# First norm and first query split taken batch by batch, and one transfer in place of three for each quarter of the stacked rows, in a four-layer attention and FFN kernel on one Trainium2 core

## Chip, cores and metric

The kernel runs on one core of a Trainium2 chip. Its time is the device time of one execution in microseconds; every number here is in microseconds unless it says ns. The kernel before takes 559.2 (median of three runs, 559.19 to 560.18).

## What is computed

The reference is a stack of four layers on `x` of shape (2, 256, 128), two batches of 256 tokens, each layer an attention and then an FFN. The first layer is the one that matters here. Cut to it:

```python
h = layernorm(x)                           # first norm, per token, no weights in it
q = h.reshape(2, 256, 16, 8)               # 16 heads of 8
k = v = ctx.reshape(2, 512, 16, 8)         # the context is key and value at once
p = softmax(einsum('bqhd,bkhd->bhqk', q, k) / sqrt(128))
x = x + einsum('bhqk,bkhd->bqhd', p, v).reshape(2, 256, 128) @ w_out.T + b_out
...                                        # FFN of 8 experts, then three more layers
```

The second layer's attention has the same form with projected keys, values and queries, and goes through the same code as "phase 1" (`a == 1`); the first layer's is "phase 0".

## The kernel before

The program is written by hand for each of the five engines: TensorE (PE, with PEld for its weight loads), VectorE (DVE), ScalarE (ACT), GpSimd (POOL) and SyncE (SP), which issues every DMA. Each engine runs its own list in order, and semaphores tie the lists together. Nothing but the written order and the waits decides when a thing runs.

**Scores in bf16 with fp32 accuracy.** A key or query in fp32 is split by `split_rows` on DVE into three bf16 parts (a copy, a subtraction, a copy, a subtraction, a copy). A score is then the product of 72 stacked rows: three blocks of 24 rows (`PROWS` = 3 parts times 8 values of a head). In `Kst` each of the three blocks is the same 24 rows, in `Qst` the blocks are the 24 rows that start at part 0, 1 and 2. With 12 rows for the subtracted maximum (`MAXR`) the contraction is over 84 rows.

**How the rows are stacked.** SP stores the parts in DRAM (`store_keys`: 3 transfers; `store_queries`: 5, since parts 0 and 1 are stored twice) and loads them back onto the partitions they belong to (`load_keys`, `load_queries`). A load is made per quarter, which is four heads, and in a quarter per block: 3 transfers of 24 rows each for the keys (24 rows of 4 KB, 96 KB) and 3 for the queries (24 rows of 2 KB, 48 KB). So a batch takes 12 key loads and 12 query loads. Each quarter has a semaphore (`k_loaded00` is batch 0, quarter 0), and each batch one for its stores (`k_stored0`).

**Order on SP.** `x`, the context of batch 0 (`ctxT`), the constants, the context of batch 1; then stores and loads of batch 0, `onesel`, the context in natural order for the values (`CTXN`, in a part of `PR`), stores and loads of batch 1, then all the weights of layers 0 and 1. The same four functions come again in phase 1, with the stores of keys, the loads of keys, and so on per batch.

**The attention loop.** `attention_cross` on PE has steps 0 to 11. A group is four heads of a batch: groups 0 to 3 are batch 0, groups 4 to 7 batch 1. In step s, PE makes the eight score blocks whose maxima are taken (`max_block`, group s, one bank each, two banks in turn), the exponent's scores of group s-2 (`scores_half`, 8 slots), and the product with the values of group s-3. In steps 0 to 2 it also has fillers (`Kparts` times `identb`, results unused). DVE reduces each block to its maximum (`max_bank`); POOL splits the maxima of a group into three parts (`split_max`, five small operations), PE turns them (`turn_max`, slot 4 of the next step), and ACT copies them into the rows of `Qst` and does the exponents. `max_block` waits at its first block of a group for the quarter's keys and queries:

```python
                if u == 0:
                    pe.wait_ge(S[f"k_loaded{b}{h0 // 4}"], 16 * NPART * (a + 1))
                    pe.wait_ge(S[f"q_loaded{b}{h0 // 4}"], 16 * NPART * (a + 1))
```

**Before the loop.** DVE takes the statistics of all four tiles of `x`, splits the keys of batch 0, normalises all four tiles, splits the queries of batch 0, the keys of batch 1, the queries of batch 1, and adds the bias `bo0`. PE turns the normalised tiles (into banks 0 and 7) between `keep_busy` matmuls, whose results nothing reads. POOL makes the reciprocal deviations and masks, waits for `CTXN`, copies it into `Vaug`, fills `onebv`, and only then begins `split_max(0)`. ACT fills the `selrow` rows of `Kst` with eight copies and waits for `setup_pool` (the copy into `Vaug`) before the loop.

Of the kernel before, what the change touches and what calls it, by code (L numbers as in the profile page):

```python
# [28 lines left out]
ALU = mybir.AluOpType  # L29
# [58 lines left out]
def mega_kernel(nc, d, out_dram):  # L88

    ctx = ExitStack()  # L90
    with ctx:
# [85 lines left out]
        CTXN = PR[:, 0:1024].rearrange("p (k n) -> p k n", k=KT)  # L177
# [41 lines left out]
        names = """ld_const ld_x ld_ctxT ld_ctxT1 ld_ctx ld_cols ld_rows sel_ready ld_onesel ld_zero rows_zero ld_wa ld_wb ld_fc1 ld_fc2  # L219
# [54 lines left out]
        NORMS = [(0, 0), (1, 0), (2, 0), (1, 1), (2, 1), (3, 0), (3, 1)] + [(k, 0) for k in range(4, 10)] + [(10, 0), (10, 1)]  # L274
# [6 lines left out]

        TURNS = [n for n in NORMS if n[0] not in (6, 8)]

# [82 lines left out]
        def _(sp):  # L366
# [86 lines left out]
        def _(pool):  # L453
# [21 lines left out]
            def rstd_after(k, b=0, tiles=slice(0, NT)):  # L475
# [10 lines left out]
            rstd_of(0)  # L486
# [10 lines left out]
            def split_max(a):  # L497

                for g in range(G):
# [13 lines left out]
            split_max(0)  # L513
# [35 lines left out]
        def _(act):  # L549
# [132 lines left out]
            act.wait_ge(s.setup_pool, 3)  # L682
# [134 lines left out]
        def _(dve):  # L817
# [121 lines left out]
            def attention(a):  # L939
# [3 lines left out]
                for step in range(G + 4):  # L943
# [183 lines left out]
            def hidden_input(n):  # L1127

                b, e = divmod(n, E)
                if n % E == 0:  # L1130
                    dve.wait_ge(s.lnT_ready, TURNS.index((2, b)))
# [432 lines left out]
        def _(pe):  # L1564
# [31 lines left out]
            def logits0(b, to):  # L1596

                pe.wait_ge(s.lnT_ready, TURNS.index((1, b)))
# [5 lines left out]
            def queries1(b, to):  # L1604

                pe.wait_ge(s.lnT_ready, TURNS.index((3, b)))
# [103 lines left out]
            def attention_cross(a):  # L1710

                for step in range(G + 4):
                    for slot in range(8):
# [22 lines left out]
                        if a == 1 and step == 0 and slot == 6:  # L1736
                            queries1(1, bank(5))
                        if a == 1 and step == 2 and slot == 0:
# [113 lines left out]
            def logits3(b):  # L1852

                pe.wait_ge(s.lnT_ready, TURNS.index((10, b)))
# [5 lines left out]
            def unit3_up(n):  # L1860

                b, e = divmod(n, E)
                pe.wait_ge(s.lnT_ready, TURNS.index((10, b)))
# [107 lines left out]
            def values3(n0, n1):  # L1971

                for n in range(n0, n1):
                    if n == 0:
                        pe.wait_ge(s.bv_ready, 2)
                        pe.wait_ge(s.rstd_ready, 2)
# [122 lines left out]
            pe.wait_ge(s.lnT_ready, 7)  # L2099
# [75 lines left out]
            pe.wait_ge(s.lnT_ready, 8)  # L2175
# [77 lines left out]
            pe.wait_ge(s.lnT_ready, 9)  # L2253
# [9 lines left out]
            pe.wait_ge(s.lnT_ready, 10)  # L2263
# [127 lines left out]
```

## Time and profile before

| what | value |
|---|---|
| median of three runs (lowest, highest) | 559.2 (559.19, 560.18) |
| span of the profiled execution | 557.4 |
| share of the span busy: PE, DVE, ACT, POOL | 90%, 64%, 56%, 11% |
| mean granted TensorE clock, share of full speed | 0.966 |
| chain that ended last, shares: PE, DVE, ACT, issue, DMA, SP's queue | 75%, 10%, 5%, 4%, 2%, 2% |
| DMA issues: keys onto `Kst`, queries onto `Qst` | 48 of 96 KB, 48 of 48 KB |

The span runs from the first to the last instruction of the profiled execution; the time of a run is 1.8 longer than that (559.2 against 557.4), which is what lies around the instructions. "Busy" counts only compute instructions. The "chain" is followed back from the last instruction, at each step to what released it; "SPq" in it is SP issuing a DMA. In the windows, "DMA share" is the mean busy share of the core's 16 DMA engines, so that 0.75 is twelve of them busy all the time. [...]

### The profile page before, as it was taken

The numbers are of one execution on the slowest core, as the hardware profiler recorded it, in microseconds if no ns is written. First come the engines' busy times: TensorE is split into PE (matmuls) and PEld (weight loads), VectorE is DVE, ScalarE is ACT, GpSimd is POOL, SyncE is SP. The second block draws the span as 40 slices with busy tenths as digits, with TensorE's granted clock in tenths as the row PEclk, the third lists the DMA queues.
The fourth block names the chain that finished last, engine by engine and source line by source line (L and its number), as shares of the span: only waits on it lengthen the run. The fifth ranks groups of instructions, "written<-read, shape, count | busy, mean of one in ns | idle before, by whom it ended". The sixth has DMA issues, their size and how long they took to land.

```text
span 557.4 us, 9259 instructions
## 1 busy us (share of the span) xinstructions
PE 503.7 (90%) x3340; PEld 308.6 (55%) x3344; DVE 354.4 (64%) x922; ACT 312.1 (56%) x537; POOL 62.5 (11%) x161
## 2 busy tenths in 40 slices
PE   5889998999979998898887699999999868988997
PEld 2334456999924444445553234555557545556987
DVE  6767746565888772496336656787773486554664
ACT  6447786463326776148357289788783043555331
POOL 4021120100011110000270000000001230000000
PEclk9889999999989999899998799999999987999999
DMA  4669301034224000000000000000000500000000
GB/s 142 198 183 405 123 4 34 2 86 132 76 74 149 1 1 1 2 0 1 1 0 1 1 0 1 1 1 2 1 2 0 228 0 1 1 2 1 2 11 10
DMA packets 11612, 26.17 MB, mean 47 GB/s; under 512 B 2128, under 2 KB 6864, under 8 KB 10928
## 3 DMA queue, kind: packets, MB, share of 16 engines
q1 hardware_dynamic: 11568, 25.59, 13.9%
q8 instruction: 27, 0.44, 0.3%
q14 instruction: 17, 0.14, 0.1%
HBM read 22.44 MB, written 3.15 MB: 46 GB/s over the span
## 4 chain that ended last, share of the span: by engine, by line
PE 75%; DVE 10%; ACT 5%; issue 4%; DMA 2%; SPq 2%; POOL 1%; DVEq 0%; ACTq 0%; POOLq 0%
PE ps L1903 6%; PE ps L1914 6%; PE ps L1929 5%; PE ps L2020 5%; PE ps L2008 5%; PE ps L1707 5%; PE ps L1791 5%; PE ps L1869 4%; PE ps L1689 4%; DVE mxs L924 3%; PE ps L1979 2%; PE ps L1881 2%; PE ps L2167 2%; PE ps L1989 2%; PE ps L1718 1%
## 5 line engine op out<-in xcount | busy, mean ns | idle before, releaser
L924 DVE TENSOR_REDUCE mxs<-ps 128x1 f32<-128x512 f32 x128 | 81.8, 682 | 23.9 <-PE ps L1707 22.5
L614 ACT ACTIVATE PR<-ps 128x1024 f32<-128x1024 f32 x80 | 77.4, 977 | 34.9 <-PE ps L1689 17.4
L1031 DVE TENSOR_REDUCE nm<-ps 128x1 f32<-128x512 f32 x64 | 41.1, 684 | 25.0 <-PE ps L1903 25.0
L1707 PE MATMUL ps<-Kst,Qst 84*128 84x512 bf16 x128 | 49.8, 398 | 6.3 <-DVE mxs L924 3.4
L655 ACT COPY PR<-ps 128x512 f32<-128x512 f32 x64 | 37.9, 596 | 16.9 <-PE ps L1914 16.9
L663 ACT ACTIVATE Qst<-ps,nm 128x512 f32<-128x512 f32 x64 | 45.5, 710 | 1.5 <-DVE nm L1031 1.3
L1689 PE MATMUL ps<-Qst,Kst 84*128 84x256 bf16 x256 | 45.8, 273 | 0.1
L1914 PEld LDWEIGHTS ps<-const_t,Qst 128*128 128x128 f32 x256 | 27.4, 140 | 24.3 <-DVE Qst L1014 11.8
L692 ACT ACTIVATE PR<-ps,cols_t 128x256 f32<-128x256 f32 x64 | 26.5, 471 | 23.4 <-PE ps L2008 23.0
L623 ACT COPY Qst<-ps 12x1024 bf16<-12x1024 bf16 x24 | 24.0, 999 | 27.6 <-PE ps L1764 27.6
L1903 PE MATMUL ps<-VX,FC 64*128 64x512 f32 x128 | 36.1, 641 | 0.1
L1914 PE MATMUL ps<-const_t,Qst 128*128 128x128 f32 x256 | 35.4, 280 | 0.9 <-ACT PR L655 0.9
L1791 PE MATMUL ps<-PR,VX 128*9 128x256 f32 x512 | 33.5, 380 | 0.0
L2020 PEld LDWEIGHTS ps<-FC,PR 128*128 128x128 f32 x256 | 30.9, 192 | 0.8
L1707 PEld LDWEIGHTS ps<-Kst,Qst 84*128 84x128 bf16 x128 | 12.7, 100 | 33.6 <-DVE mxs L924 22.6
L1689 PEld LDWEIGHTS ps<-Qst,Kst 84*128 84x128 bf16 x256 | 23.3, 97 | 14.4 <-issue 2.3
L2008 PE MATMUL ps<-parts,FC 128*128 128x256 f32 x128 | 30.4, 381 | 0.9 <-DVE scr L974 0.8
L1869 PE MATMUL ps<-scr,FC 128*128 128x256 f32 x128 | 30.6, 382 | 0.6 <-DVE scr L974 0.6
L2020 PE MATMUL ps<-FC,PR 128*128 128x128 f32 x256 | 31.0, 275 | 0.0
L1929 PE MATMUL ps<-PR,Kst 128*64 128x256 f32 x256 | 30.9, 385 | 0.0
L1014 DVE TENSOR_SCALAR Qst<-Qst,rsum 128x512 f32<-128x512 f32 x64 | 28.3, 484 | 1.1
L1989 PE MATMUL ps<-ctxT,const_t 128*128 128x512 f32 x48 | 23.6, 640 | 5.7 <-DMA const_t<-in_const 5.7
(369 smaller groups left out, 883.5 us busy)
## 6 DMA issues: line engine op xcount, KB each, us to landing
Kst<-k_rows SPq DMA_DIRECT2D x48, 96.0 KB
FC<-in_fc SPq DMA_DIRECT2D x2, 2048.0 KB, 12.0
Qst<-q_rows SPq DMA_DIRECT2D x48, 48.0 KB
FC<-in_w SPq DMA_DIRECT2D x1, 2048.0 KB, 8.7
k_rows<-REP SPq DMA_DIRECT2D x12, 128.0 KB, 2.2
REP<-in_w SPq DMA_DIRECT2D x1, 1536.0 KB, 6.8
q_rows<-REP SPq DMA_DIRECT2D x20, 64.0 KB, 2.0
FC<-in_w2e SPq DMA_DIRECT2D x1, 1024.0 KB, 10.8
```

The source lines that it names most:

```text
L614: act.activation(PRg[:, g % 2, u * 1024:u * 1024 + width], bank(3 + 2 * (n % 2), 2)[:, 0:width], ACT.Exp, scale=scale).then_inc(s.p_ready, 1)
L663: act.activation(P3[:, i % 8, :], bank(S_BANKS[n % 2][half]), ACT.Exp, bias=nm3[:, i % 8:i % 8 + 1], accum_out=sum3[:, i % 16:i % 16 + 1]) ...
L924: i = dve.tensor_reduce(m[:, u // 4, u % 4:u % 4 + 1], bank(n % 2), AX_X, ALU.max)
L1689: i = pe.matmul(bank(3 + 2 * (n % 2), 2)[:, k * SQ:(k + 1) * SQ], Kst[0:ROWS_A, b, h0 + u, k * P:(k + 1) * P], Qst[0:ROWS_A, b, h0 + u, :] ...
L1707: pe.matmul(bank(n % 2), Qst[0:ROWS_A, b, h, q0:q0 + P], Kst[0:ROWS_A, b, h, :], start=True, stop=True).then_inc(s.smax_ready, 1)
L1791: i = pe.matmul(o[32 * c:32 * c + HD + 1, :], Vaug[:, 4 * b + k, h0 + c, 0:HD + 1], pr[:, c * 1024 + k * SQ:c * 1024 + (k + 1) * SQ], star ...
L1869: i = pe.matmul(bank(2 * (n % 2) + c // 2)[:, c % 2 * SQ:(c % 2 + 1) * SQ], w13[:, e, c * P:(c + 1) * P], lnT[:, b * SQ:(b + 1) * SQ], sta ...
L1903: pe.matmul(bank(S_BANKS[n % 2][half]), Q3[d0:d0 + DH3, r, q0:q0 + P], K3[d0:d0 + DH3, r, b * SK:(b + 1) * SK], start=True, stop=True)\
L1914: ins = pe.transpose(bank(T_BANKS[half])[:, k * P:(k + 1) * P], P3[:, i % 8, k * P:(k + 1) * P], ident)
L1929: pv = pe.matmul(bank(O_BANKS[g % 2])[DH3 * c:DH3 * (c + 1), r * SQ:(r + 1) * SQ], V3[:, 4 * b + k, DH3 * (h0 + 2 * r + c):DH3 * (h0 + 2 * ...
L2008: i = pe.matmul(bank(2 * (n % 2) + c // 2)[:, c % 2 * SQ:(c % 2 + 1) * SQ], fc1[:, n % E, c * P:(c + 1) * P], hdT[:, n % 3, :], start=True ...
L2020: i = pe.matmul(bank(4 + n % 2)[:, j * P:(j + 1) * P], actT[:, n % 2, c, j * P:(j + 1) * P], fc2[:, n % E, c, :], start=(c == 0), stop=(c ...
```

## The change

1. `x` is loaded in two halves, and the statistics, the reciprocal deviation, the normalisation and the turning are done per batch. Batch 0's run first; the key split of batch 0 is opened up so that the normalisation stands between its operations.
2. The queries of batch 1 are not split before the loop. ACT copies them from bank 7 to `lnT` after its eight `selrow` copies (new semaphore `q0_copied`), and DVE splits them after the first block of step 2. The bias is added in step 3.
3. The stacked rows of a quarter come in one transfer of 72 rows where there were three of 24, for keys and for queries, in both phases. The source pattern has the three blocks as its outermost dimension (with step 0 for the keys, which are the same rows three times).
4. SP stores the queries of batch 0 ahead of any key load.
5. POOL splits the maxima of groups 0 and 1 before it waits for the context and copies it into `Vaug`; `onebv` is filled after all of phase 0's splits. The context lies in `scr` now, since the exponents may write `PR` by then. ACT no longer waits for `setup_pool`.
6. PE has 7 `keep_busy` matmuls (of two passes each) where there were 2 and 8, between the turning of batch 0 and that of batch 1.

The rest of the diff (`rows_copied`, other wait counts) renumbers waits.

```diff
-        CTXN = PR[:, 0:1024].rearrange("p (k n) -> p k n", k=KT)
+        CTXN = scr[:, T:3 * T].rearrange("p (k n) -> p k n", k=KT)
...
                 for q in range(q0, q1):
-                    for a in range(NPART):
-                        sp.dma_start(Kst[MAXR + PROWS * a:MAXR + PROWS * (a + 1), b, 4 * q:4 * q + 4, :],
-                                     Kscr[b, :, 4 * q:4 * q + 4, :]).then_inc(S[f"k_loaded{b}{q}"], 16)
+                    rows = bass.AP(Kscr.tensor, Kscr[b, 0:1, 4 * q:4 * q + 4, :].offset,
+                                   [[0, NPART], [H * SK, PROWS], [1, 4 * SK]])
+                    sp.dma_start(Kst[MAXR:ROWS_A, b, 4 * q:4 * q + 4, :], rows)\
+                        .then_inc(S[f"k_loaded{b}{q}"], 16)
...
                 for q in range(q0, q1):
-                    for a in range(NPART):
-                        sp.dma_start(Qst[MAXR + PROWS * a:MAXR + PROWS * (a + 1), b, 4 * q:4 * q + 4, :],
-                                     Qscr[b, HD * a:HD * a + PROWS, 4 * q:4 * q + 4, :])\
-                            .then_inc(S[f"q_loaded{b}{q}"], 16)
-
-            sp.dma_start(x[:, :, :], d["x"]).then_inc(s.ld_x, 16)
+                    rows = bass.AP(Qscr.tensor, Qscr[b, 0:1, 4 * q:4 * q + 4, :].offset,
+                                   [[HD * H * SQ, NPART], [H * SQ, PROWS], [1, 4 * SQ]])
+                    sp.dma_start(Qst[MAXR:ROWS_A, b, 4 * q:4 * q + 4, :], rows)\
+                        .then_inc(S[f"q_loaded{b}{q}"], 16)
+
+            sp.dma_start(x[:, 0:2, :], d["x"][:, 0:2, :]).then_inc(s.ld_x, 16)
             sp.dma_start(ctxT[:, 0:SK], d["ctxT"][:, 0:SK]).then_inc(s.ld_ctxT, 16)
             sp.dma_start(const_t[:, :], d["const"]).then_inc(s.ld_const, 16)
+            sp.dma_start(x[:, 2:4, :], d["x"][:, 2:4, :]).then_inc(s.ld_x1, 16)
             sp.dma_start(ctxT[:, SK:NK], d["ctxT"][:, SK:NK]).then_inc(s.ld_ctxT1, 16)
             store_keys(0, 0)
-            load_keys(0, 0, 0, 1)
             store_queries(0, 0)
-            load_keys(0, 0, 1, 2)
+            load_keys(0, 0, 0, 2)
...
-            rstd_of(0)
+            for b in range(B):
+                rstd_of(0, b, of_batch(b))
...
-            pool.wait_ge(s.ld_ctx, 16)
-            pool.tensor_copy(Vaug[:, :, :, 0:HD], CTXN.rearrange("p k (h c) -> p k h c", h=H))\
-                .then_inc(s.setup_pool, 1)
-            link(pool.memset(onebv[:, :], 0.0))
-            for part in range(NPART):
-                link(pool.memset(onebv[32 * part:32 * part + 1, :], 1.0))
...
-            split_max(0)
+            split_max(0, 0, 2)
+            pool.wait_ge(s.ld_ctx, 16)
+            pool.tensor_copy(Vaug[:, :, :, 0:HD], CTXN.rearrange("p k (h c) -> p k h c", h=H))\
+                .then_inc(s.setup_pool, 1)
+            split_max(0, 2, G)
+            link(pool.memset(onebv[:, :], 0.0))
+            for part in range(NPART):
+                link(pool.memset(onebv[32 * part:32 * part + 1, :], 1.0))
...
-            act.wait_ge(s.setup_pool, 3)
+            act.wait_ge(s.xn_turned, 2)
+            act.copy(lnT[:, 0:SQ], bank(7)[:, 0:SQ]).then_inc(s.q0_copied, 1)
             attention(0)
...
+                        if a == 0 and step == 2 and part == 0:
+                            dve.wait_ge(s.q0_copied, 1)
+                            split_rows(Qparts[:, :, SQ:T], lnT[:, 0:SQ], rest[:, 0:SQ], None, 'q_split')
+                        if a == 0 and step == 3 and part == 0:
+                            add_row(C["bo0"])
...
-            variances(0)
+            batch_variances(0)
             dve.wait_ge(s.ld_ctxT, 16)
-            split_rows(Kparts[:, :, 0:SK], ctxT[:, 0:SK], rest[:, 0:SK], None, 'k_split')
-            normalised(0)
-            for b in range(B):
-                if b:
-                    dve.wait_ge(s.ld_ctxT1, 16)
-                    split_rows(Kparts[:, :, SK:NK], ctxT[:, SK:NK], rest[:, 0:SK], None, 'k_split')
-                dve.wait_ge(s.xn_turned, 1)
-                split_rows(Qparts[:, :, b * SQ:(b + 1) * SQ], bank(7 * b)[:, 0:SQ], rest[:, 0:SQ], None,
-                           'q_split')
-            add_row(C["bo0"])
+            keys = ctxT[:, 0:SK]
+            signal(dve.tensor_copy(Kparts[:, 0, 0:SK], keys), 'k_split')
+            link(dve.tensor_tensor(rest[:, 0:SK], keys, Kparts[:, 0, 0:SK], ALU.subtract))
+            batch_normalised(0, 0)
...
+            dve.wait_ge(s.xn_turned, 1)
+            split_rows(Qparts[:, :, 0:SQ], bank(0)[:, 0:SQ], rest[:, 0:SQ], None, 'q_split')
+            dve.wait_ge(s.ld_x1, 16)
+            batch_variances(1)
+            dve.wait_ge(s.ld_ctxT1, 16)
+            split_rows(Kparts[:, :, SK:NK], ctxT[:, SK:NK], rest[:, 0:SK], None, 'k_split')
+            batch_normalised(0, 1)
...
-                    pe.wait_ge(S[f"k_loaded{b}{h0 // 4}"], 16 * NPART * (a + 1))
-                    pe.wait_ge(S[f"q_loaded{b}{h0 // 4}"], 16 * NPART * (a + 1))
+                    pe.wait_ge(S[f"k_loaded{b}{h0 // 4}"], 16 * (a + 1))
+                    pe.wait_ge(S[f"q_loaded{b}{h0 // 4}"], 16 * (a + 1))
...
             pe.wait_ge(s.ld_const, 16)
+            turn_rows(0, 0, bank(0))
             pe.wait_ge(s.ld_ctxT, 16)
-            keep_busy(2, 7)
-            pe.wait_ge(s.xn_ready, 1)
-            for t in range(NT):
-                i = pe.transpose(bank(7 * (t // 2))[:, (t % 2) * P:(t % 2 + 1) * P], xn[:, t, :], ident)
-            i.then_inc(s.xn_turned, 1)
-            keep_busy(8, 6)
+            keep_busy(7, 6)
+            turn_rows(0, 1, bank(7))
```

**Where the lists differ.** First SP's list in phase 0, from the first key load of batch 0 on. In the kernel before:

```order
5 L372 DMA k_rows<-REP 16x8x512 [waits k_split] x3
6 L380 DMA Kst<-k_rows 24x2048 [waits k_stored0]
7 L380 DMA Kst<-k_rows 24x2048 x2
8 L388 DMA q_rows<-REP 16x8x256 [waits q_split]
...
13 L380 DMA Kst<-k_rows 24x2048 [waits k_stored0]
14 L380 DMA Kst<-k_rows 24x2048 x2
15 L396 DMA Qst<-q_rows 24x1024 [waits q_stored0]
16 L396 DMA Qst<-q_rows 24x1024 x5
17 L380 DMA Kst<-k_rows 24x2048 [waits k_stored0]
18 L380 DMA Kst<-k_rows 24x2048 x5
```

and in the changed kernel:

```order
11 L395 DMA q_rows<-REP 16x8x256 [waits q_split]
12 L387 DMA Kst<-k_rows 72x1x2048 [waits k_stored0]
13 L387 DMA Kst<-k_rows 72x1x2048
14 L404 DMA Qst<-q_rows 72x1x1024 [waits q_stored0]
15 L404 DMA Qst<-q_rows 72x1x1024
16 L387 DMA Kst<-k_rows 72x1x2048 [waits k_stored0]
17 L387 DMA Kst<-k_rows 72x1x2048
18 L404 DMA Qst<-q_rows 72x1x1024 [waits q_stored0]
19 L404 DMA Qst<-q_rows 72x1x1024
```

The 24 loads of batch 0 are 8 now, and the first of them stands behind the five stores of the queries. The rest of SP's list keeps its order. Next DVE's list around step 2, in the changed kernel (in the kernel before, the reductions run on, and the split stands ahead of the first of them):

```order
29 L934 TENSOR_REDUCE mxs<-ps 128x1 [waits smax_ready] x16
30 L934 TENSOR_REDUCE mxs<-ps 128x1 [waits smax_ready,m_ready]
31 L911 CAST REP<-scr 128x256 [waits q0_copied]
32 L907 TENSOR_TENSOR rest<-scr,REP 128x256 [waits q_split]
33 L915 CAST REP<-rest 128x256 [waits dve_done]
34 L916 TENSOR_TENSOR rest<-rest,REP 128x256 [waits q_split]
35 L917 CAST REP<-rest 128x256 [waits dve_done]
36 L934 TENSOR_REDUCE mxs<-ps 128x1 [waits smax_ready,q_split]
```

So the stores of batch 1's queries, and on SP all loads of batch 1 behind them, now follow the first reduction of step 2.

## Rows read from the trace of the kernel before

**Rows 1.** Chain of waits, 13 to 31: start, length, what.

```profile
13.44 2.01 DMA q_rows<-REP
15.49 0.36 SPq L396
...
23.22 4.05 DMA PR<-in_ctx
27.32 1.04 POOL VX L492
...
30.87 0.28 PE ps L1764 x2
```

**Rows 2.** Timeline of PE: start, length, line, out<-in, count, idle before.

```profile
5.71 3.78 PE L1989 MATMUL ps<-ctxT,const_t 128*128 128x512 f32 x4 [5.71 <-DMA const_t<-in_const]
10.14 7.30 PE L1989 MATMUL ps<-ctxT,const_t 128*128 128x512 f32 x16
18.77 0.59 PE L1707 MATMUL ps<-Kst,Qst 84*128 84x512 bf16 x2 [1.33 <-DMA Qst<-q_rows]
...
34.72 0.38 PE L1707 MATMUL ps<-Kst,Qst 84*128 84x512 bf16 x1
...
47.60 0.38 PE L1707 MATMUL ps<-Kst,Qst 84*128 84x512 bf16 x1
...
153.47 0.60 PE L1707 MATMUL ps<-Kst,Qst 84*128 84x512 bf16 x2
```

**Rows 3.** Groups of instructions by line, 0 to 60: count, busy, mean ns, idle before.

```profile
L924 DVE TENSOR_REDUCE mxs<-ps 128x1 f32<-128x512 f32 x48 | 30.7, 684 | 11.4 <-PE ps L1707 10.9
```

**Rows 4.** Timeline of DVE, first norm and query split, phase 1's first maxima.

```profile
7.51 1.20 DVE L862 TENSOR_SCALAR xn<-x,mv,rstd 128x128 f32<-128x128 f32 x4
10.39 0.42 DVE L901 CAST REP<-ps 128x256 bf16<-128x256 f32 x1 [1.68 <-PE ps L1996]
...
12.09 0.29 DVE L907 CAST REP<-rest 128x256 bf16<-128x256 f32 x1
...
154.79 1.85 DVE L924 TENSOR_REDUCE mxs<-ps 128x1 f32<-128x512 f32 x3
```

**Rows 5.** Timeline of SP's queue: start, length, line, transfer, count.

```profile
9.73 1.16 SPq L380 DMA_DIRECT2D Kst<-k_rows  x3
10.94 3.10 SPq L388 DMA_DIRECT2D q_rows<-REP  x5
...
120.42 4.79 SPq L380 DMA_DIRECT2D Kst<-k_rows  x12
128.46 2.95 SPq L372 DMA_DIRECT2D k_rows<-REP  x3
133.14 4.80 SPq L380 DMA_DIRECT2D Kst<-k_rows  x12
140.31 3.10 SPq L388 DMA_DIRECT2D q_rows<-REP  x5
144.84 4.78 SPq L396 DMA_DIRECT2D Qst<-q_rows  x12
```

**Rows 6.** Windows, SP alone: window, its length, PEclk, DMA share, GB/s.

```profile
26.00:27.00 1.00, 1.00 0.99 351
...
31.00:34.50 3.50, 0.52 0.75 185
...
45.00:46.00 1.00, 1.00 1.11 459
...
135.00:136.00 1.00, 1.00 0.76 209
136.00:137.00 1.00, 1.00 0.69 189
137.00:138.00 1.00, 1.00 0.78 184
...
149.00:150.00 1.00, 1.00 0.46 135
```

More of the change, by code:

```diff
@@ L216, in bankb @@
             return ps[:, b, :].bitcast(BF16)
-        names = """ld_const ld_x ld_ctxT ld_ctxT1 ld_ctx ld_cols ld_rows sel_ready ld_onesel ld_zero rows_zero ld_wa ld_wb ld_fc1 ld_fc2
+        names = """q0_copied ld_const ld_x ld_x1 ld_ctxT ld_ctxT1 ld_ctx ld_cols ld_rows sel_ready ld_onesel ld_zero rows_zero ld_wa ld_wb ld_fc1 ld_fc2
             ld_w12 ld_w3s ld_b12 ld_w2 ld_wd ld_w3 ld_idx ld_w13 ld_w2e
@@ L272, in mega_kernel @@
         NUNIT = B * E
-        NORMS = [(0, 0), (1, 0), (2, 0), (1, 1), (2, 1), (3, 0), (3, 1)] + [(k, 0) for k in range(4, 10)] + [(10, 0), (10, 1)]
+        NORMS = [(0, 0), (0, 1), (1, 0), (2, 0), (1, 1), (2, 1), (3, 0), (3, 1)] + [(k, 0) for k in range(4, 10)] + [(10, 0), (10, 1)]
         def norm(k, b=0):
@@ L282, in mega_kernel, with rows_copied @@
         TURNS = [n for n in NORMS if n[0] not in (6, 8)]
+        TURNED_OUT = [n for n in TURNS if n[0] != 0]
+        def rows_copied(k, b=0):
+            return TURNED_OUT.index((k, b)) + 1
         def of_batch(b):
@@ L490, in _, with split_max @@
             pool.tensor_copy(maskb[:, 1, :], C["mask_t"]).then_inc(s.masks_ready, 1)
-            pool.wait_ge(s.ld_ctx, 16)
-            pool.tensor_copy(Vaug[:, :, :, 0:HD], CTXN.rearrange("p k (h c) -> p k h c", h=H))\
-                .then_inc(s.setup_pool, 1)
-            link(pool.memset(onebv[:, :], 0.0))
-            for part in range(NPART):
-                link(pool.memset(onebv[32 * part:32 * part + 1, :], 1.0))
-            def split_max(a):
-                for g in range(G):
+            def split_max(a, g0=0, g1=G):
+                for g in range(g0, g1):
                     m = mxs[:, g % 2, :, :]
@@ L1130, in hidden_input @@
                 if n % E == 0:
-                    dve.wait_ge(s.lnT_ready, TURNS.index((2, b)))
+                    dve.wait_ge(s.lnT_ready, rows_copied(2, b))
                 if n >= 3:
@@ L1140, in _ @@
             dve.wait_ge(s.ld_x, 16)
-            variances(0)
+            batch_variances(0)
             dve.wait_ge(s.ld_ctxT, 16)
-            split_rows(Kparts[:, :, 0:SK], ctxT[:, 0:SK], rest[:, 0:SK], None, 'k_split')
-            normalised(0)
-            for b in range(B):
-                if b:
-                    dve.wait_ge(s.ld_ctxT1, 16)
-                    split_rows(Kparts[:, :, SK:NK], ctxT[:, SK:NK], rest[:, 0:SK], None, 'k_split')
-                dve.wait_ge(s.xn_turned, 1)
-                split_rows(Qparts[:, :, b * SQ:(b + 1) * SQ], bank(7 * b)[:, 0:SQ], rest[:, 0:SQ], None,
-                           'q_split')
-            add_row(C["bo0"])
+            keys = ctxT[:, 0:SK]
+            signal(dve.tensor_copy(Kparts[:, 0, 0:SK], keys), 'k_split')
+            link(dve.tensor_tensor(rest[:, 0:SK], keys, Kparts[:, 0, 0:SK], ALU.subtract))
+            batch_normalised(0, 0)
+            signal(dve.tensor_copy(Kparts[:, 1, 0:SK], rest[:, 0:SK]), 'k_split')
+            link(dve.tensor_tensor(rest[:, 0:SK], rest[:, 0:SK], Kparts[:, 1, 0:SK], ALU.subtract))
+            signal(dve.tensor_copy(Kparts[:, 2, 0:SK], rest[:, 0:SK]), 'k_split')
+            dve.wait_ge(s.xn_turned, 1)
[5 more added lines that the diff above has]
+            batch_normalised(0, 1)
             attention(0)
@@ L1596, in logits0 @@
             def logits0(b, to):
-                pe.wait_ge(s.lnT_ready, TURNS.index((1, b)))
+                pe.wait_ge(s.lnT_ready, rows_copied(1, b))
                 for j in range(2):
@@ L1604, in queries1 @@
             def queries1(b, to):
-                pe.wait_ge(s.lnT_ready, TURNS.index((3, b)))
+                pe.wait_ge(s.lnT_ready, rows_copied(3, b))
                 pe.matmul(to[:, 0:SQ], WB["wq1"], lnT[:, b * SQ:(b + 1) * SQ], start=True, stop=True)\
@@ L1737, in attention_cross @@
                             queries1(1, bank(5))
+                        if a == 0 and step == 2 and slot == 0:
+                            pe.wait_ge(s.q0_copied, 1)
                         if a == 1 and step == 2 and slot == 0:
@@ L1852, in logits3 @@
             def logits3(b):
-                pe.wait_ge(s.lnT_ready, TURNS.index((10, b)))
+                pe.wait_ge(s.lnT_ready, rows_copied(10, b))
                 for t in (2 * b, 2 * b + 1):
@@ L1862, in unit3_up @@
                 b, e = divmod(n, E)
-                pe.wait_ge(s.lnT_ready, TURNS.index((10, b)))
+                pe.wait_ge(s.lnT_ready, rows_copied(10, b))
                 for c in range(4):
@@ L1975, in values3 @@
                         pe.wait_ge(s.bv_ready, 2)
-                        pe.wait_ge(s.rstd_ready, 2)
+                        pe.wait_ge(s.rstd_ready, norm(1) + 1)
                     if n >= 3:
@@ L2098, in _ @@
             turn_xn(4)
-            pe.wait_ge(s.lnT_ready, 7)
+            pe.wait_ge(s.lnT_ready, rows_copied(4))
             pe.wait_ge(s.ld_wd, 16)
@@ L2174, in _ @@
             turn_xn(5)
-            pe.wait_ge(s.lnT_ready, 8)
+            pe.wait_ge(s.lnT_ready, rows_copied(5))
             pe.matmul(bank(1), WD["wq2"], lnT[:, :], start=True, stop=True).then_inc(s.q2_ready, 1)
@@ L2252, in _ @@
             turn_xn(7)
-            pe.wait_ge(s.lnT_ready, 9)
+            pe.wait_ge(s.lnT_ready, rows_copied(7))
             pe.wait_ge(s.v3_act, 16)
@@ L2262, in _ @@
             turn_xn(9)
-            pe.wait_ge(s.lnT_ready, 10)
+            pe.wait_ge(s.lnT_ready, rows_copied(9))
             for pair in range(2):
```

## Prediction

> **What bounds the kernel now.** I read the chain of waits first, since it says what sets the pace in the stretch that is changed. From 13.44 to 30.87 it is almost free of compute: the last store of the queries of batch 0 lands, SP issues one load after another from 15.49 on, the context for the values goes out at 23.22 as the last of them, POOL copies it at 27.32, and only behind that does it split the first maxima, which PE turns at 30.87 [rows 1]. PE's timeline says what that costs: the first score block stands at 18.77, where PE waited for the queries' rows, the first of step 2 at 34.72, the first of step 4 at 47.60, and phase 1 begins at 153.47 [rows 2]. So steps 0 and 1 took 15.95. By DVE's reductions they need less: 48 of them have a mean of 684 ns [rows 3], and three that run back to back fill 1.85 [rows 4], so 16 take about 10.6 where nothing else holds them. The missing 5.3 are the wait for POOL and a slow clock behind each wait (below). The aim of the change is this stretch, at most 18.77 + 15.95 = 34.72 long. Everything behind it is bound by PE.
>
> **Ordering and norms.** DVE's normalisation of four tiles took 1.20 and its first query operation started at 10.39, after 1.68 of waiting for PE [rows 4]. Per batch, half of the 1.20 goes and so does the wait, since two turnings run while DVE finishes the keys: the query split starts at about 8.6, 1.8 earlier. SP needs 3.10 for the five query stores [rows 5], 0.62 each, so they run from 9.1 to 12.2, and the last lands 1.4 later, at 13.6 (now it was issued by 14.04 and landed at 15.45). The key loads, now behind them, start at 12.25. POOL's copy and fill leave the path: its first split needs only the maxima. ACT's copy of bank 7 costs nothing, as ACT has no work before the first turned maxima. The 7 `keep_busy` hold PE until about 16: four passes took 3.78 when PE started, sixteen later ones 7.30 [rows 2], so 14 take 3.8 + 10 x 0.46 = 8.4 behind a turning that ends at 7.6. That is before any row arrives (below), so it costs nothing.
>
> **Moved to DVE's middle.** The query split of batch 1 ran from 10.39 to 12.38 in its twin [rows 4], 2.0, some 1.8 from SBUF. In steps 2 and 3 PE takes 12.88 for 16 blocks, 0.80 each [rows 2], against 0.65 to 0.7 of DVE, and it is two banks ahead of DVE, so the split is hidden in part: I take 0.8 of it as exposed (bounds 0 and 1.8). The bias in step 3 (one operation of the same kind as a key subtraction) falls into the same lead: 0. Behind the split, on SP, wait the stores of batch 1's queries and all of its loads.
>
> **The loads.** This is the term that decides. In windows where only weights move, in 128 rows, the DMA share is 1.11 and 459 GB/s flow; in those where keys are loaded in 24 rows each, it stays at 0.69 to 0.78 with 184 to 209 GB/s [rows 6]. That is twelve engines of sixteen. (Query loads, at 0.46 and 135 GB/s, are held by SP's issuing instead: twelve in 4.78 [rows 5].) It fits a transfer that is dealt out to as many engines as divide its number of rows: 16 for 128 rows, 12 for 24. In the new transfer the source has three blocks outermost and 24 rows within. Dealt out by its outermost dimension it keeps **three** engines busy, and always the same three if the count starts at the first. The rows cannot show this case itself, only the pattern. [...]
>
> Price per engine: weights in long rows give 459 / 17.8 = 26 GB/s; the window with the context, 4 KB rows on all sixteen, gives 351 / 15.8 = 22; the key loads 197 / 11.9 = 17 [rows 6]. The last row is the nearest in kind, but there twelve engines crowd onto 24 partitions, which I guess is what slows them; three engines would write 24 partitions apart. So I take 24, between the first two, and keep 26 and 17 as ends. A quarter of keys is 3 x 96 KB = 295 thousand bytes, at 72 GB/s **4.1**; of queries 2.05. From issue to first byte and from last byte to semaphore I add 1.7 (the store of 64 KB took 2.01 after its issue, of which 0.2 is data [rows 1]).
>
> *Phase 0, batch 0.* The three engines get K0, K1, Q0, Q1, K2, K3, Q2, Q3. Q0 is there at 12.25 + 1.7 + 4.1 + 4.1 + 2.05 = 24.2, where it was 18.77. PE has been idle for 8 then; after the shorter wait before 31 its clock fell to 0.52 for 3.5 [rows 6], where fillers and blocks make a pair of blocks 2.1 long and not 1.3, which loses 1.3. So steps 0 and 1 take 12.0 and end at 36.2. Q2 comes at 24.2 + 2.05 + 8.2 + 2.05 = 36.5, and step 2 starts there: **+1.8** against 34.72. The whole gain of the reordering is spent.
>
> *Batch 1.* Steps 2 and 3 take 12.9 as now [rows 2], with the exposed split **+0.8**, so PE is at step 4 at 50.2. The split ends at 39.4, the fifth store is issued by 41.2, and Q of the first quarter lies behind four K on the engines: 41.2 + 1.7 + 16.4 + 2.05 = 61.35. PE stands still for **11.1**. The clock behind that costs another **1.7** (3.5 of PE-bound work at half speed). Later quarters follow 2.05 apart against 6.4 a step. The context lands near 39 and POOL copies it before the maxima of step 2 are ready: 0. The weights, behind these loads on three engines, come some 20 after 67; the first FFN wants them behind step 11, over 40 after step 4: 0.
>
> *Phase 1*, by the clock of before [rows 5]. Keys of batch 0 are issued at 120.42 and occupy the engines to 137.8 (now their issue ends at 125.2). The stores of batch 1's keys, issued from 128.46, end behind them at 139.4; its loads follow to 156.8, then the query stores, landed at 158.2, then Q0 at 158.2 + 1.7 + 2.05 = 162.0. PE asks at 153.47 and DVE's first maximum was at 154.79 [rows 2, 4], which would be 162.4 now: **+7.5**, and 1.3 for the clock: **+8.8**. Batch 1's queries are in time.
>
> **Sum**: 1.8 + 0.8 + 11.1 + 1.7 + 8.8 = 24.2 on a span of 557.4, so 581.6, and with the 1.8 around it 583.4; the median of 559.2 has the same distance to the span. I forecast **583**. At 26 GB/s the terms are 0.7 + 0.8 + 9.7 + 1.7 + 6.0 = 18.9 (578), at 17 they are 10.5 + 0.8 + 18.3 + 1.7 + 21.9 = 53 (612). The likeliest case's own range is 574 to 604. A difference under 0.2%, 1.1 us, can't be told from none.
>
> **Rivals.**
> *Spread as before (faster).* The transfer is cut up so that twelve or more engines carry it, by its 72 rows in the destination. For it: the destination's rows are the same partitions, and the hardware need not deal by the source. Against it: the 0.69 to 0.78 for 24 rows, which shows that rows are dealt by a divisor and not evenly [rows 6]. Then Q0 lands at 16.5, about when PE is done with the fillers; steps 0 and 1 take 10.6 with up to 1.3 for the clock, POOL has its split ready long before slot 4 of step 1, and step 2 starts at 27.8, 6.9 earlier. Less 0.8 for the split: 6.1, or **553**. Batch 1 is on time (loaded by 40.8, wanted at 41.5), phase 1 doesn't wait for loads either way. The point where it turns: with six engines a key quarter takes 2.05, step 2 starts about 3 earlier and nothing stalls; with five or fewer batch 1's loads begin to hold step 4.
> *Three slow engines.* The 17 GB/s belong to these rows and not to the crowding: **612**, the end worked out above. For it: they are the same 4 KB rows onto the same partitions. Against: 22 to 26 elsewhere.
> *Three engines, all hidden.* The waits at step 4 and in phase 1 would have to vanish, and only the first +1.8 would be left: **561**. Against: 16.4 of transfer in front of the first queries of batch 1, and 9 between the issue and step 4.
>
> **Chances.** Three engines with 24 GB/s or near: 0.77. Spread as before: 0.16. Slow: 0.05. Hidden: 0.02. The second is faster, the others slower, but a few hundredths of the hidden case and of a half-good spread may end within 0.2%: same 0.03, slower 0.81. Leaving out the fast case and the tails together would leave out more than 2 in 10, so the range has to reach both: 552 to 604.
>
> **What would show it.** In the profile of the changed kernel: a DMA share near 0.19 (3 of 16) in windows between 15 and 36, with some 70 GB/s; the first score block at 24 and not at 16.5; a wait of PE of about 11 at the first block of step 4, put down to the DMA of queries; another of 8 or so where phase 1 starts; SP's queue waiting long for `k_rows`. The reordering is right if POOL's first split starts as soon as the maxima are there and the turn of step 1 waits for nothing, whatever the loads do. The prediction is wrong if the share stays at 0.7 or above during key loads; then everything after "The loads" falls and the first rival holds. If the share is 0.19 but the rate is 50 GB/s, only the size was off.

## The result and the profile after

The changed kernel takes **588.1** (median of four runs, 587.49 to 589.5) against 559.2 before: a ratio of 1.052 (95% interval 1.050 to 1.055), 28.9 more. The span went from 557.4 to 585.8, the mean granted clock from 0.966 to 0.941. Ratios here and below compare fast runs alone: of all executions one was slow, the highest of run 5 (570.24).

PE's timeline of the changed kernel, the rows that answer to [rows 2]; L1726 is the score block:

```profile
25.37 1.01 PE L1726 MATMUL ps<-Kst,Qst 84*128 84x512 bf16 x2 [9.38 <-DMA Qst<-q_rows]
...
37.27 0.38 PE L1726 MATMUL ps<-Kst,Qst 84*128 84x512 bf16 x1
...
41.01 0.39 PE L1726 MATMUL ps<-Kst,Qst 84*128 84x512 bf16 x1 [1.83 <-DVE mxs L934]
...
62.14 0.58 PE L1726 MATMUL ps<-Kst,Qst 84*128 84x512 bf16 x1 [8.07 <-issue]
...
181.46 1.01 PE L1726 MATMUL ps<-Kst,Qst 84*128 84x512 bf16 x2 [9.81 <-DMA Qst<-q_rows]
```

The first block waits for the rows of the queries until 25.37; step 2 starts at 37.27, 2.55 later than before; step 4 starts at 62.14, 14.5 later; phase 1 starts at 181.46, 28.0 later. The group of these blocks on the profile's page says what PE waited for most (9.38 and 9.81 make the 19.2):

```profile
L1726 PE MATMUL ps<-Kst,Qst 84*128 84x512 bf16 x128 | 52.3, 420 | 33.8 <-DMA Qst<-q_rows 19.2
```

Windows of the changed kernel, the DMA queues alone, beside [rows 6] (window, its length, PEclk, DMA share, GB/s; PEclk is the granted TensorE clock, 1.00 at full speed):

```profile
18.00:21.00 3.00, 0.60 0.17 70
21.00:24.00 3.00, 0.50 0.19 78
24.00:27.00 3.00, 0.50 0.20 78
...
50.00:56.00 6.00, 1.00 0.19 79
...
172.00:175.00 3.00, 1.00 0.20 81
```

A share of 0.19 is three of sixteen engines; 78 GB/s over three are 26 each. It stays at 0.19 while several loads are under way, so they are the same three. SP's queue, beside [rows 5] (start, length, line, transfer, count):

```profile
12.13 1.62 SPq L387 DMA_DIRECT2D Kst<-k_rows  x2
13.80 1.42 SPq L404 DMA_DIRECT2D Qst<-q_rows  x2
15.27 5.59 SPq L387 DMA_DIRECT2D Kst<-k_rows  x2
20.91 4.06 SPq L404 DMA_DIRECT2D Qst<-q_rows  x2
25.01 3.56 SPq L418 DMA_DIRECT2D onesel<-in_onesel  x1
...
38.67 3.08 SPq L395 DMA_DIRECT2D q_rows<-REP  x5
41.80 2.96 SPq L387 DMA_DIRECT2D Kst<-k_rows  x4
44.81 12.18 SPq L404 DMA_DIRECT2D Qst<-q_rows  x4
...
157.50 2.95 SPq L387 DMA_DIRECT2D Kst<-k_rows  x4
160.51 7.38 SPq L395 DMA_DIRECT2D q_rows<-REP  x5
176.69 2.99 SPq L404 DMA_DIRECT2D Qst<-q_rows  x4
```

Even the issuing is held up: four transfers of queries took SP 12.18 to issue at 44.81 and 2.99 at 176.69, when nothing was in front of them.

The trace also holds the moments at which the semaphore of each transfer rose. For the first query load of batch 0, issued at 13.80, there are four: 14.91, and then 24.89, 24.98 and 25.13. A quarter's three loads of 24 rows in the kernel before have 39, which is 13 each. So there is one early rise and then three here, twelve there, which are the engines that the shares of 0.19 and 0.69 to 0.78 give. The first query load of batch 1 has its last rise at 62.05, and PE goes on at 62.14. The profile puts that wait of 8.07 down to "issue", which means that it shows no releaser; by the landing it is the wait for the rows.

The clock, in windows of PE (busy, count, PEclk, share, GB/s):

```profile
36.00:42.00 6.00, 4.17 (x23) 1.00 0.32 107
42.00:46.00 4.00, 4.00 (x16) 0.57 0.21 57
62.00:68.00 6.00, 5.86 (x31) 0.50 1.07 285
68.00:72.00 4.00, 3.95 (x30) 0.77 1.00 359
181.00:186.00 5.00, 4.32 (x11) 0.51 0.52 155
```

Behind each stop of PE (1.83 at 41.01, 8.07 at 62.14, 9.81 at 181.46) the clock is low, 0.57, 0.50 and 0.51 in the windows above, where [rows 2] had PE at work.

### The profile page after: what moved, and what is told of

Read it like the earlier page. It is cut to its first block, busy times and chain, and to the rows that moved or that the text cites. A ratio compares the mean times of both kernels' runs of the same rounds, so it can differ in the third digit from the quotient of the medians.

```text
span 585.8 us, 9189 instructions
## 1 busy us (share of the span) xinstructions
PE 505.6 (86%) x3334; PEld 309.3 (53%) x3338; DVE 355.1 (61%) x922; ACT 312.3 (53%) x538; POOL 64.9 (11%) x163
## 4 chain that ended last, share of the span: by engine, by line
PE 68%; DVE 11%; DMA 6%; issue 6%; ACT 5%; SPq 2%; POOL 2%; DVEq 0%; ACTq 0%; POOLq 0%
PE ps L1726 6%; PE ps L1924 5%; PE ps L1935 5%; PE ps L1950 5%; PE ps L1812 5%; PE ps L1708 4%; PE ps L1890 4%; PE ps L2026 3%; DVE mxs L934 3%; PE ps L2038 3%; DMA Qst<-q_rows 3%; PE ps L1737 2%; PE ps L2000 2%; PE ps L1902 2%; PE ps L2185 2%
## 5 line engine op out<-in xcount | busy, mean ns | idle before, releaser
L1726 PE MATMUL ps<-Kst,Qst 84*128 84x512 bf16 x128 | 52.3, 420 | 33.8 <-DMA Qst<-q_rows 19.2
L1708 PE MATMUL ps<-Qst,Kst 84*128 84x256 bf16 x256 | 47.8, 282 | 0.1
L1726 PEld LDWEIGHTS ps<-Kst,Qst 84*128 84x128 bf16 x128 | 12.9, 102 | 60.1 <-issue 34.1
L478 POOL TENSOR_SCALAR ve<-mv 128x2 f32<-128x2 f32 (+1 forms) x13 | 3.3, 252 | 234.4 <-DVE mv L855 89.4
```

What stands on the lines that cost most here:

```text
L1708: i = pe.matmul(bank(3 + 2 * (n % 2), 2)[:, k * SQ:(k + 1) * SQ], Kst[0:ROWS_A, b, h0 + u, k * P:(k + 1) * P], Qst[0:ROWS_A, b, h0 + u, :] ...
L1726: pe.matmul(bank(n % 2), Qst[0:ROWS_A, b, h, q0:q0 + P], Kst[0:ROWS_A, b, h, :], start=True, stop=True).then_inc(s.smax_ready, 1)
```

## The experiments

Below, "gained" and "lost" at a place are differences between the starts of the same reduction of DVE in two profiled executions. Each group of runs had its own runs of the kernel before beside it (medians 558.1 to 558.6), so the ratios, with their 95% intervals, are what is compared.

**1. The change with three loads a quarter.** Only the merging is undone, for the keys as shown, for the queries in the same way, and in the counts that PE waits for.

```diff
-                    rows = bass.AP(Kscr.tensor, Kscr[b, 0:1, 4 * q:4 * q + 4, :].offset,
-                                   [[0, NPART], [H * SK, PROWS], [1, 4 * SK]])
-                    sp.dma_start(Kst[MAXR:ROWS_A, b, 4 * q:4 * q + 4, :], rows)\
-                        .then_inc(S[f"k_loaded{b}{q}"], 16)
+                    for a in range(NPART):
+                        sp.dma_start(Kst[MAXR + PROWS * a:MAXR + PROWS * (a + 1), b, 4 * q:4 * q + 4, :],
+                                     Kscr[b, :, 4 * q:4 * q + 4, :]).then_inc(S[f"k_loaded{b}{q}"], 16)
...
```

> The changed kernel with one part undone: a quarter's stacked rows come in three transfers of 24 rows again, everything else as changed. Theory (the merged transfer runs on three DMA engines, and its two stalls are the loss): both stalls go, the first score block stands near 16.5, step 2 begins near 27.8. Against the profile of the changed kernel the query split in step 2 and the clock behind it cost some 4, more than the 0.8 that I had, so I expect 555 (553 to 558). Rival (the loss comes from the new order: query stores ahead of key loads, the split of batch 1's queries in step 2, the later loads of batch 1): most of the 28.9 stays, 575 or more.

Measured: 562.3, ratio 1.005 (1.002 to 1.009), 7 more than expected. So the merging costs about 26 of the 29; but the rest of the change, which I had priced at a gain of 6, loses 3. PE's timeline and windows:

```profile
18.17 0.59 PE L1725 MATMUL ps<-Kst,Qst 84*128 84x512 bf16 x2 [2.79 <-DMA Qst<-q_rows]
...
33.19 0.39 PE L1725 MATMUL ps<-Kst,Qst 84*128 84x512 bf16 x1 [2.46 <-DVE mxs L933]
```

```profile
33.00:36.00 3.00, 2.81 (x13) 0.74 0.50 141
36.00:42.00 6.00, 6.00 (x21) 0.50 0.72 198
42.00:48.00 6.00, 5.96 (x32) 0.50 0.82 242
48.00:52.00 4.00, 4.00 (x27) 0.56 1.05 393
52.00:56.00 4.00, 4.00 (x37) 1.00 1.00 426
```

Step 2's first reduction starts 6.0 earlier than before, as the first rival had it (6.9). Then PE stands still for 2.46 while DVE splits, and runs at 0.50 to 0.56 until 52: by step 4 the first reduction is 3.8 late. Nearly ten were lost in steps 2 and 3, where I had put 0.8. DVE's timeline of the same kernel shows one more cost:

```profile
30.61 0.29 DVE L914 CAST REP<-rest 128x256 bf16<-128x256 f32 x1
...
31.40 1.01 DVE L916 CAST REP<-rest 128x256 bf16<-128x256 f32 x1
```

The last cast took 1.01, the same one before it 0.29. POOL's copy of the context lay beside it, from 31.06 to 32.26, and the cast ended at 32.41, 0.15 behind it. In the change, where that copy started at 40.82 and so behind the split, the same cast took 0.29. In runs 4, 5 and 9 below the cast also took 1.01 and ended 0.15 to 0.16 behind the copy. So it is long where the copy lies beside it, and ends with it; what holds it there, no run shows.

**2. The kernel before with merged transfers**, and **3. the change with them in phase 0 alone.**

> The kernel before with the merged transfers alone. Three-engine theory: at 26 GB/s per engine the context lands near 36.5, behind all loads of batch 0, and POOL's first split near 40 where it ended at 30.8, so step 2 is 9 late; batch 1 costs 1 to 2 more; phase 1 begins some 9 to 10 later. Sum 20 to 23: 581 (577 to 585). Rival (the loss needs the new order): within 1% of 559.

> The changed kernel with merged transfers in phase 0 and three transfers per quarter in phase 1. Three-engine theory: phase 1's share of the loss goes, which the profile of the changed kernel puts at 10.4 (the shift against before grows from 18.1 to 28.5 there), and nothing else: 578 (576 to 580). Rival (the phase 1 stall comes from something earlier, such as the weights landing late): 585 or more.

Measured: 583.2, ratio 1.045 (1.039 to 1.051), and 576.7, ratio 1.032 (1.027 to 1.036). Merging alone, with nothing else changed, makes the kernel 25 slower; left out of phase 1 it gives back 11. In run 2 the context for the values queues on the same engines (13 rises of its semaphore by 32.32, the last three at 39.04 to 39.37), and PE waits 8.74 for POOL in step 1:

```profile
42.98 0.38 PE L1765 MATMUL ps<-identb,mp 128*12 128x128 bf16 x2 [8.74 <-POOL mp L511]
```

Its step 2 starts 12.6 late, where the change with its POOL part is 2.5 late; but both start step 4 at about the same time (61.29 and 62.14), because there both have to wait for the first queries of batch 1, which land at 61.20 and 62.05. Run 2 stands 0.62 for them, the change 8.07.

**4. One transfer, source of 72 rows in one dimension**, and **5. in six blocks of twelve.**

```diff
-                                   [[0, NPART], [H * SK, PROWS], [1, 4 * SK]])
+                                   [[5 * SK, NPART * PROWS], [1, 4 * SK]])
...
+                                   [[61 * SK, 6], [5 * SK, 12], [1, 4 * SK]])
```

Shown is the source pattern of the keys; that of the queries is changed alike. Both runs read other rows of the same scratch, so their scores are of wrong data.

> The changed kernel, still one transfer per quarter with 72 rows of 4 KB (keys) and 2 KB (queries) and the same bytes, but the source pattern is one dimension of 72 rows, 5 x 512 elements apart, where it was 3 blocks of 24. The rows it reads are other rows of the same scratch, so scores are of wrong data; no work is left out. If the number of engines is a divisor of the outermost dimension, it is 12 now: the DMA share in key loads goes to about 0.75, and the time to that of the run with three transfers or 1 to 2 below it, since SP issues 8 transfers where it issued 24: 554 (552 to 557). Rival (a merged transfer of 72 rows is slow by itself, or the hardware deals by something else): 588, as the changed kernel.

> The changed kernel, one transfer of 72 rows per quarter and the same bytes, with a source pattern of 6 blocks of 12 rows (again other rows of the scratch, so scores are of wrong data; no work is left out). If the outermost dimension sets the number of engines, 6 work: a DMA share near 0.37 and some 156 GB/s in key loads, the first score block near 18.5, no wait at step 4 or in phase 1, and the time of the run with three transfers: 562 (556 to 565). Rival (any pattern that needs more than one dimension for its rows is slow): 588.

Measured: 561.6, ratio 1.004 (1.000 to 1.007), and 563.6, ratio 1.008 (1.005 to 1.011). Run 4's share is as expected and its time 8 above it, as that of run 1; run 5 is within its range. Windows of the DMA queues, first of run 4, then of run 5:

```profile
13.00:15.00 2.00, 1.00 0.63 193
15.00:17.00 2.00, 1.00 0.79 217
...
36.00:38.00 2.00, 0.50 0.66 207
```

```profile
15.00:17.00 2.00, 1.00 0.39 160
...
40.00:42.00 2.00, 1.00 0.38 158
42.00:44.00 2.00, 1.00 0.41 164
```

Same bytes, same destination, same number of transfers: the share is 0.19, 0.38 and about 0.7 for an outermost source dimension of 3, 6 and 72. The semaphores count the same: 4, 7 and 13 rises for a transfer, one early and then 3, 6 and 12. So the outermost dimension of the source sets how many engines work. The destination has 72 rows in all three; what its pattern does to the number was not tried. That the three blocks of the change read the same rows again is not it, since run 1 reads them again too, at a share of 0.75 and 195 GB/s from 36 to 38.

In time, run 4 equals run 1: one transfer in place of three brings nothing here, however it is dealt out. The first score block starts at 18.17 in run 1 and at 19.82 in run 5 with six engines.

Run 5 holds something else. Its split stops PE in step 2 for exactly as long as in run 1:

```profile
36.91 0.39 PE L1726 MATMUL ps<-Kst,Qst 84*128 84x512 bf16 x1 [2.46 <-DVE mxs L934]
```

But its windows from 28 to 70 all show a clock of 1.00, and from the first reduction of step 2 to that of step 3 it loses 2.6, where run 1 loses 5.2.

**6 to 9. The place of the split, and the POOL part alone.** All four load in three transfers. Run 6 splits batch 1's queries before the loop, run 7 puts its five operations behind the first five blocks of step 2, run 8 is the kernel before with only item 5 of the change (POOL's order, the context in `scr`), run 9 is run 1 with ten matmuls in PE's gap:

```diff
                     for slot in range(8):
+                        if a == 0 and step == 2 and slot == 3:
+                            for _ in range(10):
+                                pe.matmul(bank(7), identb[:, :], Kparts[:, 0, 0:SK], start=True, stop=True)
                         if step < G:
                             max_block(a, step, slot)
```

> Three transfers per quarter, and the query split of batch 1 stands before the loop, on DVE behind the second norm, straight from bank 7 (ACT's copy is gone). Theory (the reordering gains 6 by step 2, and the split in step 2 gives it all back: PE idle for 2.5, then TensorE's clock at 0.50 for some 17): the split runs from 15.7 to 17.7, inside the wait for the first rows at 18.2; step 2 begins at 28.8 and the 6 stay: 553 (551 to 555). Rival (the clock falls in steps 2 to 4 for another reason, such as the load of PE and DMA together): 558 or more.

> Three transfers per quarter, and the five operations of batch 1's query split stand one each behind the first five blocks of step 2, so that PE never waits for more than one of them. Theory (an idle stretch of over 2 is what brings the clock down): the same 1.8 of DVE work costs about 1 and the clock stays up: 554 to 556. Rival (DVE's added work itself is what costs): 560 or more, as with the split in one piece.

> The kernel before with only POOL's part of the change: the maxima of groups 0 and 1 are split before the context is waited for and copied, and the context lies in scr. Theory: PE's wait of 2.4 before 30.87 goes, and the slow clock behind it (3.5 at half speed, some 1.3): 3.5 to 4.5 faster, 555 (554 to 556.5). Rival (the wait is only moved, to the key loads or to ACT): 558 or more.

> The change with three loads a quarter, and ten more matmuls on PE (the same kind as the fillers of step 2, written to bank 7) ahead of the block of step 2 at which PE stood still for 2.46. Clock theory: what that kernel lost behind the 6.0 it had gained by step 2 is the clock (0.50 from 36 to 48) and not the split itself, so with PE kept busy through the split only the 2.2 or so of the stop stay: reductions 3.8 earlier than before from step 4 on, span 553.6, time 555.5, and the highest run no longer 8 above the lowest. Rival (the split holds DVE, and DVE holds all that follows): the ten matmuls change nothing, the time stays at 562.

| run | median | ratio to before (95%) |
|---|---|---|
| 1 split in one piece in step 2 | 562.3 | 1.005 (1.002 to 1.009) |
| 9 the same, fillers in the gap | 556.5 | 0.998 (0.996 to 1.001) |
| 7 split spread over five blocks | 558.2 | 1.000 (0.997 to 1.003) |
| 6 split before the loop | 556.1 | 0.995 (0.992 to 0.997) |
| 8 POOL part alone | 553.0 | **0.989** (0.986 to 0.992) |

Run 9 is the one that separates clock and split. Its windows of PE and the row at the gap:

```profile
30.62 2.32 PE L1734 MATMUL ps<-REP,identb 128*128 128x512 bf16 x10
33.25 0.39 PE L1725 MATMUL ps<-Kst,Qst 84*128 84x512 bf16 x1 [0.30 <-DVE mxs L933]
```

```profile
33.00:36.00 3.00, 2.75 (x17) 1.00 0.53 148
36.00:42.00 6.00, 5.12 (x42) 1.00 0.74 200
42.00:48.00 6.00, 5.87 (x57) 1.00 0.79 258
```

The useful block after the gap starts at 33.25, no earlier than the 33.19 of run 1, and from there 6.4 are gained until step 4 (2.6 early where run 1 is 3.8 late), by work whose results nobody reads. So of run 1's loss of nearly ten in its profiled execution, 6.4 is the clock and the remaining 3.4 is the split and its bias operation. Run 5 agrees from the other side: without fillers, but with the clock up, it loses in step 2 the same 2.6 as run 9. The medians are 5.8 apart; by the ratios, 1.005 and 0.998, it is 3.9. Run 1's own ten runs went from 556.3 at a mean clock of 0.978 to 564.3 at 0.963, which would fit a clock that falls there in most executions and not in all; run 9's went from 555.7 to 559.6.

Run 8 shows where the useful part of the change was: PE's wait for POOL goes, PEclk is 1.00 in every window from 10 to 72, and step 2 starts 5.4 earlier, which stays until phase 1; there 1.2 of it is lost, with a clock of 0.51 from 161 to 164. It beats both kernels. Run 6, with everything of the change but the merging and the split's place, is 3 slower than run 8 (0.995 against 0.989): splitting the norm by batch and storing the queries first bring nothing on top of it, and rather cost. Its first block starts at 18.32, against 18.71 in run 8, but PE has idled 1.92 before it against 1.17, and runs at 0.62 from 18 to 24 where run 8 has 1.00; eight reductions later it is 2.1 behind run 8. That the clock alone does this was not tried.

Runs 6 and 7 both came out slower than expected, 3 above 553 and 2 above 556. In run 7 the spread operations keep the clock at 1.00 from 24 to 70, but the stores of batch 1's queries are issued over 31.11 to 35.71, and the first loads behind them land at 46.02: PE stands for 1.69 at step 4, until 46.11. Spreading the split delays the loads that follow it.

**10. The change as it is, with the split before the loop.**

> The change with its merged transfers, but the query split of batch 1 ahead of the loop, straight from bank 7, with no copy by ACT. Three-engine theory: steps 0 and 1 wait for the rows as in the change (step 2 about 2.5 later than before); the stop of 1.83 in step 2 and the slow clock behind it (together 3.6 in the change) go; the loads of batch 1 are no longer issued behind a split at 38 to 40, so they follow those of batch 0 on the three engines from about 37, and the first queries of batch 1 are there at about 56 and not at 62. PE still stands still at step 4, phase 1 still loses some 10. Time 582, 6 under the change. Rival (the split's place matters little here, since the transfers set both ends): 588 as the change; rival (the split was most of the loss): under 575.

Measured: 587.3, ratio 1.052 (1.047 to 1.057), which can't be told from the change. The expectation failed. There is no gap in step 2 any more and step 3 starts 3.4 earlier than in the change; then PE waits 11.34 where it waited 8.07, and step 4 starts at 62.04. SP's queue shows why the loads did not start earlier:

```profile
29.57 3.76 SPq L378 DMA_DIRECT2D k_rows<-REP  x3
33.37 3.16 SPq L395 DMA_DIRECT2D q_rows<-REP  x5
41.26 2.96 SPq L387 DMA_DIRECT2D Kst<-k_rows  x4
```

The loads of batch 1 wait for its stores to land, and the stores, issued at 29.57 and 33.37, were only done at about 41, once batch 0's loads were through. In phase 0 as in phase 1 the stores of a batch queue behind the loads of the one before; the split was never what held them: in the change, too, the last store of batch 1's keys lands at 41.79 and the first load goes at 41.80.

**11. Run 8 with more fillers**, ahead of the first blocks and in a wait of 1.72 in phase 1, seven matmuls.

> The kernel before with only the POOL part (552.98), two more filler passes ahead of the first blocks (10 and not 8, in a wait of 1.17) and seven more matmuls ahead of the block of phase 1, step 1, at which PE stood still for 1.72 while DVE split queries. Clock theory: the clock of 0.51 between 161 and 164 goes, which cost 1.3 there; time 551.5. Rival (PE's waits there are for DVE, and a faster PE only waits longer): 553 as without them.

Measured: 552.7, ratio 0.990 (0.986 to 0.994), the same as run 8. In the profiled execution the clock stays at 1.00 there (161 to 164, where run 8 had 0.51) and 2.3 are gained at that place, but the two medians are 0.3 apart: no gain can be claimed.

## Why the prediction was right, and where its terms were off

The forecast was 583 for 588.1, and the likeliest case is the one that happened, for the reason given: share 0.19, the same three engines, PE waiting for query rows three times. By its own steps, on the span:

| term | forecast | measured | from |
|---|---|---|---|
| step 2 starts later | 1.8 | 2.5 | 37.27 against 34.72 |
| split, then the wait at step 4 | 0.8 + 11.1 | 12.0 | 62.14 against 47.60, less 2.55 |
| clock behind it | 1.7 | 3.7 | 181.46 less 9.81 against 153.47, less 14.5 |
| phase 1, wait and clock | 7.5 + 1.3 | 10.2 | the rest of 28.4 |
| sum | 24.2 | 28.4 | spans |

Of the last row, by DVE's first reduction in phase 1 (182.08 against 154.79, less the 18.1 that it was late before), 9.2 are the wait and 1.2 come behind it.

*The loads.* That a transfer is dealt out by its outermost dimension was my assumption, and no row of the kernel before shows it; the runs do, with 3, 6 and 12 engines for 3, 6 and 72. The number of engines was right; the rate was 26 each and not 24, at which the forecast gave 578. It came out longer all the same, because a load takes longer to get going than I had it. K0 was issued at 12.13 and landed at 19.45, which is 7.3, and 295 thousand bytes at 78 GB/s take 3.8; so 3.5 are left, where I had 1.7. K1 landed 3.8 behind it and Q0 1.9 behind that, which is the rate alone. In phase 1 Q0's load took 4.5 from its issue to landing (the chain has it as 4.52), and I had 3.75. The two errors nearly cancel: Q0 was there at 25.1 for 24.2.

*What batch 1's loads wait for.* I had them follow the split and the stores of the queries, from 41.2. They went at 41.80, but what released them was the landing of the key stores, issued at 29.86 and held up behind the loads of batch 0. I had seen that wait in phase 1 and not here. That the two moments lie 0.6 apart is luck, and the 11.1 rests on it; run 10 has no split in front and still starts them at 41.26.

*The clock behind a wait.* This is the term that was most mis-sized, 1.7 for 3.7; the wait in phase 1 is next, 7.5 for 9.2. I took 3.5 at half speed from the one example in [rows 6]. After 8 of standing still the windows show 0.50 for six and 0.77 for four more, which is 6 x 0.50 + 4 x 0.23 = 3.9 lost. It isn't a fixed price either: run 5 has a stop of 1.87 at the same block with a clock of 1.00 behind it.

*The split in step 2.* I put 0.8 with bounds 0 and 1.8, and called it hidden in part by PE's lead of two banks. The two banks are the lead: PE stopped after them, for 1.83. With the clock of 0.57 behind, the next group's first reduction is 3.6 further back (run 10 against the change: 3.4). None of it reaches the total, since step 4 waits for rows that land at 62 either way (run 10). So the 0.8 as a term of the sum was wrong both ways: too small as a local cost, and hidden as a global one. The range of the cost lacked a term, the clock.

*The rivals.* "Spread as before" gave 553, and what it describes is run 4: 561.6. Its step 2 does start early, but it carried the same 0.8 for a step that loses nearly ten. So a transfer dealt out over twelve engines would not have made the change faster either, and the 0.16 that I gave to faster rested on a case in which it isn't. With six engines I had said that nothing stalls and that step 2 starts 3 earlier: run 5 starts it 2.3 earlier, near enough, but it does stand 1.87 at step 4.

*Held.* The share, the rate and the three waits are there, though the profile puts only the first and the last down to the DMA of queries, and not the one at step 4, of which I had said it. POOL's part, the waits that go with it, and the order of SP's stores moved as described. The wait for POOL's first split is gone in the change: the split of step 0's maxima runs at 32.23, right behind them, and step 1's turning waits for nothing. What I did not see is that POOL's part alone was worth more than the rest of the change together.

## What to carry to other kernels

Before merging transfers, look at the outermost dimension of the source, which set here how many DMA engines worked: 3, 6 and 12 for 3, 6 and 72. Three in place of 12 cost 25, and the saved issues brought nothing. When an operation moves into a loop in which PE is ahead by two buffers, price the stop, and next to it the case that the clock stays low behind it (0.50 to 0.56 from 36 to 52 in run 1, 1.00 in run 5); filling the stop with dummy matmuls gave back some 4 (3.9 by the ratios, 5.8 by the medians). And undo a compound change part by part: one of its six parts, alone, was 1.1% faster than the kernel before (0.989, 0.986 to 0.992).

## What the runs showed of the hardware that I had not expected

- A stop of 2.46 was followed by some 16 at about half clock in run 1 (36 to 52), a stop of 8.07 in the change by some 8. The same stop of 2.46 had 0.50 behind it in runs 1 and 4 and 1.00 in run 5, and stops at step 4 of 1.87 (run 5) and 1.69 (run 7) had 1.00 behind them, where one of 1.83 in step 2 of the change had 0.57. So neither whether the clock falls nor how long it stays down follows from the length of the stop; what decides it stays open. The first wait before the blocks (1.17 to 2.96) was followed by 1.00 in runs 1, 8 and 9 and by 0.62 and 0.74 in run 6 and the kernel before.
- Issuing stalled in the change while loads on three engines were under way: 12.18 for four transfers that took 2.99 with nothing in front of them, 7.38 for five stores whose own issue takes 3.1.
- A cast of DVE took 1.01 in place of 0.29 beside a copy on POOL, in runs 1, 4, 5 and 9, and 0.29 in the change, where the copy came later. That moving the copy would give the 0.7 back was not tried.
- Three engines carried 26 GB/s each (78 GB/s at a share of 0.19), and six the same (160 GB/s at a share of 0.39), where twelve carried 17 each with rows of the same length (184 to 209 GB/s at 0.69 to 0.78). That the twelve crowd onto 24 partitions, as I guessed, isn't shown: run 4's twelve engines write 72 partitions and carry no more (193 to 217 GB/s).
